# Modulation rows of the next layers loaded through GpSimd's queue, set-up loads later in SyncE's queue

**Profiler page.** One profiled execution on the slowest core, in us unless ns is written; L12 is line 12 of the kernel. 1 busy time (PEld: TensorE's weight loads), 2 busy tenths in 40 slices (PEclk: granted clock), 3 DMA queues, 4 the chain that ended last, 5 costly groups with the idle time before them and its releaser, 6 DMA issues.

```text
span 620.2 us, 19974 instructions
## 1 busy us (share of the span) xinstructions
PE 539.7 (87%) x6464; PEld 376.4 (61%) x6464; DVE 470.8 (76%) x1478; ACT 459.1 (74%) x1127; POOL 392.7 (63%) x1100
## 2 busy tenths in 40 slices
PE   7548669999998989989999899999989988888886
PEld 2214447777666666666766666666666656666665
DVE  3546567777998999989887787888889988877431
ACT  1126358888888888888888778778798878887653
POOL 4234353566766777676666645566888899977432
PEclk8757689999999999999999999999999999999989
DMA  8967465776566445886556646845655364243200
GB/s 249 298 160 170 118 117 114 185 158 153 111 120 108 108 92 110 184 170 127 128 119 113 121 100 116 162 118 122 129 128 128 73 93 72 55 77 66 57 11 30
DMA packets 162555, 75.50 MB, mean 122 GB/s; under 512 B 138634, under 2 KB 160266, under 8 KB 162454
## 3 DMA queue, kind: packets, MB, share of 16 engines
q1 hardware_dynamic: 160630, 72.04, 54.6%
q10 hardware_dynamic: 1824, 2.19, 1.1%
HBM read 38.47 MB, written 1.40 MB: 64 GB/s over the span
## 4 chain that ended last, share of the span: by engine, by line
PE 36%; DVE 23%; DMA 15%; issue 10%; POOL 9%; ACT 5%; DVEq 0%; SPq 0%; ACTq 0%; POOLq 0%
DMA qkT<-stack 12%; DVE mx L1274 12%; PE bank L696 7%; PE bank L788 4%; PE bank L642 4%; PE bank L766 4%; PE bank L656 3%; PE bank L732 2%; ACT e L930 2%; PE bank L798 1%; PE bank L679 1%; PE bank L733 1%; ACT L966 1%; ACT stack L908 1%; POOL qy L1528 1%
## 5 line engine op out<-in xcount | busy, mean ns | idle before, releaser
L1274 DVE TENSOR_REDUCE mx<-bank 128x4 f32<-128x512 f32 x256 | 162.4, 681 | 15.5 <-PE bank L656 14.3
L930 ACT ACTIVATE e<-bank 128x512 f32<-128x512 f32 x256 | 136.0, 595 | 38.6 <-PE bank L679 37.2
L1537 POOL TENSOR_TENSOR stack<-rem,stack 128x144 bf16<-128x144 f32 x128 | 57.1, 458 | 78.9 <-ACT stack L916 75.9
L766 PE MATMUL bank<-h2A,wa 128*128 128x256 f32 x256 | 80.0, 401 | 1.5 <-ACT h2A L956 1.5
L788 PE MATMUL bank<-w,gT 128*128 128x144 f32 x512 | 81.1, 295 | 0.0
L696 PE MATMUL bank<-e,v 128*32 128x128 f32 x2048 | 72.6, 284 | 1.3 <-DVE mx L1274 0.2
L642 PE MATMUL bank<-wa,hA 128*128 128x432 f32 x128 | 68.3, 617 | 2.9 <-DVE rem L1173 1.6
L788 PEld LDWEIGHTS bank<-w,gT 128*128 128x128 f32 x512 | 68.5, 191 | 2.5
L696 PEld LDWEIGHTS bank<-e,v 128*32 128x32 f32 x2048 | 55.2, 113 | 14.0 <-issue 13.7
L656 PE MATMUL bank<-qkT 60*128 60x128 bf16 x1024 | 46.6, 222 | 15.6 <-DMA qkT<-stack 14.3
L656 PEld LDWEIGHTS bank<-qkT 60*128 60x128 bf16 x1024 | 31.8, 96 | 46.4 <-issue 25.3
(11 more groups left out here) (150 smaller groups left out, 1358.5 us busy)
## 6 DMA issues: line engine op xcount, KB each, us to landing
mod<-mod_scratch SPq DMA_DIRECT2D x60, 432.0 KB, 4.6
wa<-in_wcat SPq DMA_DIRECT2D x4, 576.0 KB, 4.9
qkT<-mT SPq DMA_DIRECT2D x128, 6.0 KB
ws_raw<-in_wlast SPq DMA_DIRECT2D x4, 445.5 KB
mod<-in_wcat SPq DMA_DIRECT2D x4, 432.0 KB, 6.2
mod<-mod_scratch ACTq DMA_DIRECT2D x4, 432.0 KB, 5.8
w<-in_w2cat SPq DMA_DIRECT2D x4, 360.0 KB, 7.1
out_x<-x SPq DMA_DIRECT2D x8, 144.0 KB, 1.9
```

The source lines that it names most:

```text
L766: pe.matmul(dst, wa[:, w, cols], h2A[:, par, :], start=True, stop=False)
L930: act.activation(e[:, par, g * GRP:(g + 1) * GRP, :], bank[K_BANK[par][g]][:], ACT.Exp, scale=float(D) ** -0.5).then_inc(e_rdy[g], 1)
L1274: dve.tensor_reduce(mx[:, par, g * GRP:(g + 1) * GRP], bank[S_BANK[par][g]][:].rearrange("p (h k) -> p h k", k=T), AX_X, ALU.max).then_inc ...
L1537: pool.tensor_tensor(slots[:, of, k, 0:D], heads(rem[:, par, :])[:, of, :], slots[:, of, 3, 0:D], ALU.subtract).then_inc((x3q_rdy, x3k_rdy ...
```

**Timings so far.**

| | before |
|---|---|
| time, median of 3 runs | 622.23 us (622.11 to 624.83) |
| profiled execution: time, span | 622.07 us, 620.2 us |
| granted TensorE clock, mean | 0.959 |
| busy: PE, DVE, ACT, POOL | 87%, 76%, 74%, 63% |
| busy PE weight loads | 61% |
| chain that ended last: PE, DVE, DMA, issue, POOL, ACT | 36%, 23%, 15%, 10%, 9%, 5% |
| of the chain: transposing DMA `qkT<-stack`, maxima `mx` on DVE | 12%, 12% |
| loads `mod<-mod_scratch`, 432 KB each | 60 by SyncE's queue, 4 by ACT's; median 4.6 us to landing |

**Reference program.**

```python
ada = jax.nn.silu(c) @ W_ada + b_ada
shift_msa, scale_msa, gate_msa, shift_mlp, scale_mlp, gate_mlp = jnp.split(ada, 6, axis=-1)
h = _modulate(_layernorm(x), shift_msa, scale_msa)          # x * (1.0 + scale) + shift
x = x + gate_msa * _attention(h, W_qkv, b_qkv, W_proj, b_proj)
h = _modulate(_layernorm(x), shift_mlp, scale_mlp)
mlp = jax.nn.gelu(h @ W_fc1 + b_fc1, approximate=True) @ W_fc2 + b_fc2
x = x + gate_mlp * mlp
```

**Modification.** The loads of modulation rows for layers 1 to 3 (24 of `mod1`, 24 of `mod2`) are issued by GpSimd at the end of its period, instead of by SyncE between the transposes; `mod2`'s are issued in the place of pair `t - 7` instead of `t - 6`. They count on four new semaphores, two for each half. In SyncE's queue, the loads of layer 0's rows move from the periods from 0 on to those from 2 on, the tables of q and k from period 1 to 5, and the weights of layer 1 from period 2 to one part each in periods 4, 5 and 6; the load of `ws_raw` stays in period 0. The work on the q/k table on DVE moves from period 4 to 7.

```diff
--- before.py
+++ after.py
@@ -172,6 +172,7 @@
         ld_x = [sem(f"ld_x{q}") for q in range(4)]
         ld_ada, ld_w = ([sem(f"{n}{i}") for i in range(2)] for n in ("ld_ada", "ld_w"))
         ld_mod1, ld_mod2 = ([sem(f"{n}_{j}") for j in range(PAIRS)] for n in ("ld_mod1", "ld_mod2"))
+        next_in = [[sem(f"next{half}_in{i}") for i in range(2)] for half in range(2)]
         set_ones, set_zero, set_stack, set_idb, set_gain, silu_done = sems(
             "set_ones", "set_zero", "set_stack", "set_idb", "set_gain", "silu_done")
         ada_mm, ada_sc, ada_b1, ada_mod, ada_gate = sems("ada_mm", "ada_sc", "ada_b1", "ada_mod", "ada_gate")
@@ -247,14 +248,25 @@
         def load_mod(eng, l, half, j):
 
             of = slice(2 * j, 2 * j + 2)
+            done = next_in[half][j % 2] if l else (ld_mod1, ld_mod2)[half][j]
             eng.dma_start((mod1, mod2)[half][:, of],
                           scratch[of, l, half * 3 * C:(half + 1) * 3 * C].partition_broadcast(P)
-                          ).then_inc((ld_mod1, ld_mod2)[half][j], 16)
+                          ).then_inc(done, 16)
+
+        def has_mod(eng, half, l, j):
+
+            if l:
+                eng.wait_ge(next_in[half][j % 2], 16 * (PAIRS // 2 * (l - 1) + j // 2 + 1))
+            else:
+                eng.wait_ge((ld_mod1, ld_mod2)[half][j], 16)
+
+        def load_w_part(eng, l, part):
+            to, of = ((wa[:, l % 2, :], wcat[l, 0:P, 0:WCOLS]), (wb[:, l % 2, :], wproj[l]), (w2[:, l % 2], w2cat[l]))[part]
+            eng.dma_start(to, of).then_inc(ld_w[l % 2], 16)
 
         def load_w(eng, l):
-            eng.dma_start(wa[:, l % 2, :], wcat[l, 0:P, 0:WCOLS]).then_inc(ld_w[l % 2], 16)
-            eng.dma_start(wb[:, l % 2, :], wproj[l]).then_inc(ld_w[l % 2], 16)
-            eng.dma_start(w2[:, l % 2], w2cat[l]).then_inc(ld_w[l % 2], 16)
+            for part in range(3):
+                load_w_part(eng, l, part)
 
         def load_ada(eng, l):
             eng.dma_start(ada_a[:, l, :], wcat[l, 0:P, ADA:]).then_inc(ld_ada[l // 2], 16)
@@ -308,19 +320,17 @@
 
             def first_loads(t):
 
-                if t < PAIRS // 2:
-                    load_mod(sp, 0, 0, PAIRS // 2 + t)
-                if t < PAIRS:
-                    load_mod(sp, 0, 1, t)
                 if t == 0:
                     next_ws(1)
-                elif t == 1:
+                elif t == 5:
                     sp.dma_start(qk_g[:], qkaff[:, 0, :].partition_broadcast(P)).then_inc(ld_qk, 16)
                     sp.dma_start(qk_b[:], qkaff[1, 1, :].partition_broadcast(P)).then_inc(ld_qk, 16)
-                elif t == 2:
-                    load_w(sp, 1)
-                elif t == 3:
-                    sp.wait_ge(mod_out[1], 32 * (L - 1))
+                if 2 <= t < 2 + PAIRS // 2:
+                    load_mod(sp, 0, 0, PAIRS // 2 + t - 2)
+                if 2 <= t < 2 + PAIRS:
+                    load_mod(sp, 0, 1, t - 2)
+                if 4 <= t < 7:
+                    load_w_part(sp, 1, t - 4)
 
             def stack_rows(b):
 
@@ -345,17 +355,6 @@
                     sp.dma_start(qkT[HW * half + MROW:HW * half + MROW + 3, b % QT_BUFS, 0],
                                  mT[24 * half:24 * half + 24, par, :]).then_inc(m_rows[par], 16)
 
-            def next_mod1(p):
-
-                if is_pair(p) and p + PAIRS < NP:
-                    sp.wait_ge(gate_rdy, 2 * p + 2)
-                    load_mod(sp, p // PAIRS + 1, 0, p % PAIRS)
-
-            def next_mod2(p):
-                if is_pair(p) and p + PAIRS < NP:
-                    sp.wait_ge(gate2_rdy, p + 1)
-                    load_mod(sp, p // PAIRS + 1, 1, p % PAIRS)
-
             def next_weights(p):
 
                 if is_pair(p) and p % PAIRS == PAIRS - 1 and p // PAIRS + 2 < L:
@@ -371,9 +370,7 @@
 
             for t in range(NP + 10):
                 stack_rows(2 * t - 3)
-                next_mod1(t - 4)
                 maxima_rows(2 * t - 4)
-                next_mod2(t - 6)
                 stack_rows(2 * t - 2)
                 maxima_rows(2 * t - 3)
                 first_loads(t)
@@ -1114,7 +1111,7 @@
 
             def query_gain(t):
 
-                if t == 4:
+                if t == 7:
                     dve.wait_ge(ld_qk, 32)
                     dve.tensor_scalar(qk_g[:, 0, :], qk_g[:, 0, :], float(D) ** 0.5, None, ALU.mult).then_inc(set_gain, 1)
 
@@ -1138,7 +1135,7 @@
                     dve.wait_ge(rstd0_rdy, lb // 4 + 1)
                 else:
                     dve.wait_ge(rstd1_rdy, b // 2 - PAIRS + 1)
-                dve.wait_ge(ld_mod1[lb // 2], 16 * (l + 1))
+                has_mod(dve, 0, l, lb // 2)
                 ge(dve, hT_pe, b - 1)
                 to, of = hs[:, par, :], x[:, lb, :]
                 mean, rstd, scale = mv1[:, lb, 0:1], rstd1[:, lb:lb + 1], mod1[:, lb, SCALE:SCALE + C]
@@ -1301,7 +1298,7 @@
                 if is_batch(b):
                     dve.wait_ge(proj_pe, b + 1)
                     ge(dve, x_att, b - 1)
-                    dve.wait_ge(ld_mod1[b % B // 2], 16 * (b // B + 1))
+                    has_mod(dve, 0, b // B, b % B // 2)
                     dve.tensor_tensor(gated[:, b % 2, :], bank[PJ_BANK[b % 2]][:, 0:C],
                                       mod1[:, b % B, GATE:GATE + C], ALU.mult).then_inc(gate_rdy, 1)
 
@@ -1327,7 +1324,7 @@
                     return
                 par, l, lb = p % 2, p // PAIRS, p % PAIRS * 2 + u
                 dve.wait_ge(rstd2_rdy, p + 1)
-                dve.wait_ge(ld_mod2[lb // 2], 16 * (l + 1))
+                has_mod(dve, 1, l, lb // 2)
                 ge(dve, h2T_pe, p - 1)
                 to, of = hs2[:, par, u, :], x[:, lb, :]
                 mean, rstd, scale = mv2[:, par, u, 0:1], rstd2[:, par, u:u + 1], mod2[:, lb, SCALE:SCALE + C]
@@ -1646,6 +1643,22 @@
                     pool.tensor_tensor(rstd1[:, 2 * j:2 * j + 2], var1[:, p % 2, :], half_neg[:, 0:2], ALU.pow
                                        ).then_inc(rstd1_rdy, 1)
 
+            def next_mod1(p):
+
+                if is_pair(p) and p + PAIRS < NP:
+                    if p == 0:
+                        pool.wait_ge(mod_out[1], 32 * (L - 1))
+                    pool.wait_ge(gate_rdy, 2 * p + 2)
+                    ge(pool, next_in[0][p % 2], 16 * (p // 2))
+                    load_mod(pool, p // PAIRS + 1, 0, p % PAIRS)
+
+            def next_mod2(p):
+
+                if is_pair(p) and p + PAIRS < NP:
+                    pool.wait_ge(gate2_rdy, p + 1)
+                    ge(pool, next_in[1][p % 2], 16 * (p // 2))
+                    load_mod(pool, p // PAIRS + 1, 1, p % PAIRS)
+
             for t in range(NP + 7):
                 scale1(2 * t)
                 shift2(t - 5)
@@ -1686,6 +1699,8 @@
                 max4(2 * t - 3)
                 root1(t - 7)
                 scale2(t - 4)
+                next_mod1(t - 4)
+                next_mod2(t - 7)
                 if t < 3:
                     first_root(t + 1)
```

**Predicted.** It took the kernel as bound first by transposing DMAs waiting behind loads, later by a chain through PE, DVE's maxima, POOL's stack and transposes. The sum was 622.2 - 4 - 5 + 4 = 617 us, range 606 to 630 us.

**Effect.** The edit cost 2.9% of the run time.

| | before | after |
|---|---|---|
| time, median of 4 runs | 623.53 us (622.11 to 625.56) | 641.11 us (639.93 to 647.58) |
| ratio, 95% interval | | 1.0292 (1.024 to 1.0343) |
| profiled execution: time, span | 622.07, 620.2 us | 640.26, 638.5 us |

The kernel became 2.9% slower, by 17.6 us. In the file after, the programs of the engines stand a few lines elsewhere: L355 issues the maxima rows (L345 before), L345 the transposes (L335), L252 the modulation rows (L250), L676 is the second pass of scores (L679).

A forecast was written before the change was run, and what follows sets the result against it.

The forecast's parts named there:

- Relief of SyncE's queue: Steady periods: 48 modulation loads leave the queue where transposes wait; half of 10 us on the chain, 5 us, gained.
- POOL's two issues a period: In 24 periods, two 1 us issues start POOL's next stages 1.1 us late; of 26 us, 4 reach the end.
- The start: First periods, pipeline filling: with loads removed ahead of the first two periods' transposes, 4 us of 6.1 excess are gained.
- The other side: Issues at 1.48 us start POOL's periods late; a third of 49 us, less 9 gained, makes 629 us; chance slower 0.25.

**Why the prediction was wrong.**

The main cause: 48 loads of 432 KB, issued by GpSimd, travel on a queue of their own beside the short transfers that PE waits for, and POOL pays for the issues. With these loads cut to 16 of 432 columns (the later layers then compute with partly old rows) the changed kernel took 630.08 us in place of 641.11, so the traffic is worth 11.0 us; the same cut with SyncE issuing them took 623.30 us, so POOL's issues are worth 6.8 us. The kernel lost 17.6 us (ratio 1.0292, 1.024 to 1.0343). The two shares must add up to about that, as the last of these kernels is as fast as the one before; what the runs show is how the loss divides. By the ratios to runs made beside each (1.0292, 1.0065 and 0.9970) the shares are 2.3% and 1.0%, about 14 and 6 us: either way the traffic is the larger.

- **Relief of SyncE's queue, 5 us expected as a gain: the step that failed most, by its sign.** It took the excess of some ten transposes over their median as the cost of the loads ahead of them, and half of it as a gain. But with SyncE issuing the loads of 16 columns the kernel gained only 0.9 us over SyncE issuing the full ones (624.15 to 623.30 us), and eight transposes of over 5 us stood on its chain from 180 us on, ten in the kernel before (9.7 and 10.9 us in sum over the median of 4.6). So the loads made little of the excess: in their old place their traffic cost almost nothing, and there was nothing like 5 us to win. In SyncE's program each load went out behind a transpose or a pair of maxima rows, in the same queue; on a queue of their own the loads have no place in that order. In the changed kernel, in three periods in a row, the loads were issued 0.1 to 0.8 us after the second maxima rows of the period; over 28 periods these rows took 4.54 us in the mean instead of 2.84. Until maxima rows landed, PE's matmuls sat idle 13.3 us and its weight loads 19.8, where before only the weight loads did, for 3.6. The prediction said that the loads use the same DMA engines at other moments, and didn't ask what those moments meet.
- The Trainium skill, in "DMA: Bandwidth & Descriptors", section "Issuing engines are not separate DMA queues", says that DMAs of all issuing engines end on the same 16 DMA engines and interleave, whoever started them. The trace agrees: short rows of 12 KB that met the loads of the other queue took up to 5.92 us, against a mean of 2.84 before, and with the traffic cut PE's waits for maxima rows, matmuls and weight loads added, fell from 33.0 to 2.0 us.
- The Trainium skill, in "DMA: Bandwidth & Descriptors", section "SWDGE vs HWDGE vs iDMA", says that GpSimd's and SyncE's DMAs feed different queues inside each DMA engine, which takes turns between them. That fits what the maxima rows show; no run here shows the turns themselves.
- **POOL's two issues a period, 4 us expected as a loss: right in sign, too small.** One was put at 1 us and took 0.77, so its cost was even overestimated; what reached the end was underestimated, 6.8 us of 36.9. Two powers of 128x2 in the issues' place, without the loads, cost 10.1 us for 47.0 us of POOL. The prediction had given a pair of issues 0.9 us of POOL's idle time; it then let 4 of 26 us of lateness reach the end, and more did; which of POOL's later stages carried it, no run separates.
- **The start, 4 us expected as a gain: seen early, and given back.** With the set-up loads moved alone the kernel took 624.15 us (ratio 0.9981, 0.9949 to 1.0013), no gain that could be told apart from nothing. In the changed kernel the early transpose that took 8.58 us takes 4.3, and the ninth transpose starts 3.0 us earlier, but the same loads now meet transposes further on (7.09 us at 91 us, 6.66 at 110), and by the sixteenth the gain is lost. The loads were moved, not removed, and the prediction put nothing for what they meet in the later periods.
- **The other side** was named as POOL's time alone, at 629 us. With the issues and hardly any traffic the kernel did take 630.08 us, but that agreement is luck: the 629 held 16 us of loss by POOL, at 1.48 us an issue, and 9 us of gain, and measured were 6.8 us, at 0.77 us an issue, and no gain. The time of 641.11 lies outside the range because the larger share, the traffic, stood in the sum as a gain.

What stays open: which collision carries how much of the 11.0 us. With the issues three POOL operations later the second maxima rows were back at 3.06 us in the mean, and the kernel took 644.68 us, while PE's waits for POOL's `bs` rose. With the issues in POOL's idle time it took 642.81 us; layers 1 and 2 lost little more, but transposes of 6.5 us stood on the chain in layer 3. Neither place was free, and a kernel with these issues on POOL, the full traffic and no short transfer beside it wasn't tried. Nor does a run separate the second queue from its larger packets: of the 48 loads' packets 3,840 had 5,184 bytes on GpSimd's queue, where SyncE's had 1,728. And the granted clock, 0.949 in the mean in place of 0.959, may carry a part of the loss; no run measured it by itself.

**What to carry to other kernels.**

Where one queue carries bulk loads between short transfers that an engine waits for, count what the loads cost in place (here 0.9 us, within the noise) before moving them, by a run with tiny loads. A bulk load on another queue can meet any of the short transfers: the three places tried in POOL's period cost 2.8 to 3.0%. GpSimd's issues have to be charged as POOL time: 0.77 us each here, of which about a fifth reached the end. A load that is only moved to a later period is a gain only if that period has room.

**What the runs showed of the hardware.**

The 48 loads made 5,376 packets and 21.24 MB on GpSimd's queue, 3,840 of them of 5,184 bytes; on SyncE's queue they had made 13,056 (160,630 packets before, 147,574 after), 12,288 of them of 1,728 bytes. An issue took POOL 0.77 us with 432 columns and 0.77 us with 16, so its price didn't depend on the bytes of a row. And where POOL did two wide elementwise operations (128x288) in the issues' place, DVE's `hs<-x,rstd` of the attention norm (128x144) took 0.65 us in the mean; with two powers of 128x2 there, as long on POOL, they took 0.28.
